# The router's exp written with tanh in the first feed forward of a macaron block

## The diff under test

In the router of the first feed forward alone, ScalarE computes t = tanh(z/2) in place of exp(z), with z the logit less the row's maximum. VectorE, in `weigh`, forms (1 + t) times the mask, 1 - t, the reciprocal of the latter, and their product, where it formed exp times the mask before. The negated maximum is halved.

```diff
-        nc.vector.tensor_scalar(self.neg[:, :], self.best[:, :, 0], -1.0, None, ALU.mult).then_inc(self.neg_ready, 1)
+        nc.vector.tensor_scalar(self.neg[:, :], self.best[:, :, 0], -1.0 if self.long_rows else -0.5, None, ALU.mult).then_inc(self.neg_ready, 1)
...
-            last = self.nc.scalar.activation(self.exp_s[:, s, :], self.logits_s[:, s, :], ACT.Exp, bias=self.neg[:, s:s + 1])
+            if self.long_rows:
+                last = self.nc.scalar.activation(self.exp_s[:, s, :], self.logits_s[:, s, :], ACT.Exp, bias=self.neg[:, s:s + 1])
+            else:
+                last = self.nc.scalar.activation(self.exp_s[:, s, :], self.logits_s[:, s, :], ACT.Tanh, bias=self.neg[:, s:s + 1], scale=0.5)
...
-        nc.vector.tensor_tensor(weight, self.exp_s[:, :, :], self.mask[:, :, :], ALU.mult).then_inc(self.weighed, 1)
+        if self.long_rows:
+            nc.vector.tensor_tensor(weight, self.exp_s[:, :, :], self.mask[:, :, :], ALU.mult).then_inc(self.weighed, 1)
+        else:
+            half_tanh, below = self.exp_s, self.rest
+            nc.vector.tensor_scalar(below[:, :, :], half_tanh[:, :, :], -1.0, 1.0, ALU.mult, ALU.add).then_inc(self.ratio, 1)
+            nc.vector.scalar_tensor_tensor(out=weight, in0=half_tanh[:, :, :], scalar=1.0, in1=self.mask[:, :, :], op0=ALU.add, op1=ALU.mult)
+            dve.wait_ge(self.ratio, 2 * r + 1)
+            nc.vector.reciprocal(below[:, :, :], below[:, :, :]).then_inc(self.ratio, 1)
+            dve.wait_ge(self.ratio, 2 * r + 2)
+            nc.vector.tensor_tensor(weight, weight, below[:, :, :], ALU.mult).then_inc(self.weighed, 1)
```

More of the change, by code:

```diff
@@ L60, in __init__ @@
         self.counted, self.weighed = s("counted"), s("weighed")
+        self.ratio = None if long_rows else s("ratio")
         self.index_ready, self.row_ready = s("index_ready"), s("row_ready")
```

## What the kernel has to compute

```python
logits = x @ gate_w.T                       # x: 4096 tokens x 128, normalised; 64 experts
probs = softmax(logits)
top_w, top_i = top_k(probs, 8)
top_w = top_w / sum(top_w)
cw = zeros((T, E)).at[arange(T)[:, None], top_i].add(top_w)
for wg, wu, wd, w_e in experts:             # F = 96
    acc += (silu(x @ wg) * (x @ wu)) @ wd * w_e[:, None]

x = x + 0.5 * ffn(layernorm(x))
x = x + attn(layernorm(x))
x = x + 0.5 * ffn(layernorm(x))
```

## Baseline

| what | before |
|---|---|
| median of three runs | 1757.08 us (1756.32 to 1758.01) |
| the profiled execution | 1761.77 us, its span 1760.0 us |
| busy, share of the span | PE 80%, PEld 64%, DVE 59%, ACT 59%, POOL 63% |
| first feed forward, 96 to 567 us | three groups of expert pairs |
| ScalarE table loads in the first 760 us | 25, of 1283 ns each |
| VectorE's product in `weigh` (L175), 128x128 | 286 ns, 16 times |
| VectorE's reciprocal (L181), 128x2 | 166 ns |

### Profiler output for the unedited kernel

One profiled execution on the slowest core, in us unless ns is written; L12 is line 12 of the kernel. 1 busy time (PEld: TensorE's weight loads), 2 busy tenths in 40 slices (PEclk: granted clock), 3 DMA queues, 4 the chain that ended last, 5 costly groups with the idle time before them and its releaser, 6 DMA issues.

```text
span 1760.0 us, 38548 instructions
## 1 busy us (share of the span) xinstructions
PE 1401.5 (80%) x9699; PEld 1131.0 (64%) x9699; DVE 1033.7 (59%) x4280; ACT 1046.5 (59%) x3169; POOL 1112.5 (63%) x1171
## 2 busy tenths in 40 slices
PE   1248989898997999999999999999467777777737
PEld 0137878887886666676666766677256666666635
DVE  4325545553443788888988898888533333333325
ACT  0028857775765777777777777777235544455520
POOL 5766735677770527676767676643657777777750
PEclk9999989998998999999999999999679999899969
DMA  9967867787886602121212121111154444444438
GB/s 376 386 211 224 245 186 217 232 245 200 227 226 178 207 19 64 57 66 59 64 59 66 57 64 59 52 40 40 62 153 136 139 134 137 134 138 139 131 112 358
DMA packets 255858, 259.59 MB, mean 147 GB/s; under 512 B 34080, under 2 KB 230816, under 8 KB 253088
## 3 DMA queue, kind: packets, MB, share of 16 engines
q1 hardware_dynamic: 212496, 166.86, 31.7%
q0 software_dynamic: 43008, 90.25, 15.6%
q10 hardware_dynamic: 144, 0.03, 0.0%
HBM read 126.45 MB, written 130.55 MB: 146 GB/s over the span
## 4 chain that ended last, share of the span: by engine, by line
PE 24%; DVE 16%; issue 10%; POOL 9%; DMA 6%; ACT 2%; SPq 1%; DVEq 0%; POOLq 0%; ACTq 0%
POOL y_rows L1324 7%; PE bank L778 5%; PE bank L766 4%; PE bank L788 4%; DMA y_rows<-ys,e_index 4%; PE bank L799 4%; DVE neg_max L974 4%; DVE prob L984 3%; PE bank L759 2%; DMA parts<-y_rows 2%; PE bank L808 2%; POOL placed_rows L195 2%; PE bank L368 1%; DVE rows_of L574 1%; DVE ctxT L992 1%
## 5 line engine op out<-in xcount | busy, mean ns | idle before, releaser
L1324 POOL DMA_INDIRECT y_rows<-ys,e_index x320 | 310.0, 969 | 112.5 <-issue 77.7
L195 POOL DMA_INDIRECT placed_group<-xr,index x256 | 246.7, 964 | 142.0 <-issue 77.0
L195 POOL DMA_INDIRECT placed_rows<-xr,index x256 | 259.7, 1015 | 117.6 <-issue 73.7
L387 DVE SCALAR_TENSOR_TENSOR z_e_h<-bank,z_xg,z_e_silu 128x96 f32<-128x96 f32 x448 | 121.3, 312 | 248.8 <-ACT z_e_silu L379 233.7
L883 ACT ACTIVATE prob<-bank,neg_max 128x256 f32<-128x256 f32 x512 | 237.0, 472 | 31.0 <-DVE neg_max L974 29.9
L368 PE MATMUL bank<-expert_s,z_e_xT 128*128 x896 | 197.0, 344 | 14.7 <-ACT z_e_xT L359 7.5
L974 DVE TENSOR_REDUCE neg_max<-bank 128x2 f32<-128x512 f32 x256 | 174.4, 682 | 27.1 <-PE bank L778 27.0
L706 POOL DMA_INDIRECT rows_of<-y_group,index_y x160 | 153.8, 962 | 46.9 <-issue 46.0
L984 DVE TENSOR_SCALAR prob<-prob,row_inv 128x256 f32<-128x256 f32 x512 | 168.2, 370 | 9.0
L891 ACT ACTIVATE probT<-bank 128x512 f32<-128x512 f32 x256 | 153.4, 599 | 31.3 <-PE bank L788 16.0
L788 PE MATMUL bank<-ident,prob 128*128 128x128 f32 x1024 | 163.6, 283 | 5.7 <-DVE prob L984 1.4
(11 more groups left out here) (238 smaller groups left out, 3214.9 us busy)
## 6 DMA issues: line engine op xcount, KB each, us to landing
z_xg<-placed_group SPq DMA_DIRECT2D x448, 96.0 KB
xg<-placed_rows SPq DMA_DIRECT2D x320, 104.0 KB
y_group<-z_ys SPq DMA_DIRECT2D x224, 128.0 KB
placed_group<-zeros SPq DMA_DIRECT2D x3, 6144.0 KB, 19.8
parts<-y_rows SPq DMA_DIRECT2D x16, 1024.0 KB, 20.6
expert_s<-in_expert_w SPq DMA_DIRECT2D x4, 2560.0 KB
placed_rows<-zeros SPq DMA_DIRECT2D x1, 6656.0 KB
y_rows<-ys,e_index POOLq DMA_INDIRECT x320
```

What stands on the lines that cost most here:

```text
L195: self.nc.gpsimd.indirect_dma_start(out=table, out_offset=bass.IndirectOffsetOnAxis(ap=self.index[:, r, s, k:k + 1], axis=0), in_=self.xr[ ...
L387: last = self.nc.vector.scalar_tensor_tensor(out=self.h_s[:, q % 2, n, :], in0=self.gate_of(q)[:, n, F:GU], scalar=self.xg[:, (2 * q + n) ...
L1324: nc.gpsimd.indirect_dma_start(out=y_rows, out_offset=bass.IndirectOffsetOnAxis(ap=e_index[:, c // IDX_GROUP % IDX_SLOTS, c % IDX_GROUP:c ...
```

## On the chip

The edit hardly moved the run time (-0.24%).

| | before | changed |
|---|---|---|
| median (15 runs each, the same chips) | 1756.48 us | 1752.33 us |
| lowest to highest | 1752.34 to 1761.97 us | 1749.13 to 1758.44 us |
| the profiled execution, its span | 1761.77 us, 1760.0 us | 1758.44 us, 1756.7 us |

The ratio of the changed kernel to the one before is 0.9976, with a 95% interval of 0.9965 to 0.9987: about 4 us faster, where 15 us were forecast. Both profiled executions happen to lie 5 to 6 us above the median of their kernel. They can be compared with each other, but not to the microsecond with the experiments' traces, so the kernel before was profiled once more, in an execution of 1757.26 us.

The account below looks back on a forecast made before the run. The prediction took the pairs to be bound by table-load stalls, with GpSimd's row placements as second limit: first border 1.5 us earlier, second 15 us, kept to the end; 1757.1 - 15 = 1742 us, range 1738 to 1750.

Parts of the forecast that it names:

- Tanh and silu share a table, 22 loads go: ScalarE, eleven router rounds between expert pairs: 22 table loads of 1.283 us go, five rounds' worth in the first group, six in the second.
- A round loses 2.5 us to its two loads: Expert pairs: the stall reaches TensorE, 2.5 us lost per router round, so 12.5 us in the first group, 15 in the second.
- VectorE takes back about 1 us, if the reciprocal costs like the product beside it, and only from the moment at which GpSimd can start: Three more 128x128 operations on VectorE, reciprocal at 0.29 us: of 2.5 us at GpSimd's start, 1.5 us are left.
- In the first phase, ahead of all pairs, VectorE's added work costs nothing: First phase: GpSimd waits there for the clearing of the table, so VectorE's extra operations cost nothing.
- GpSimd's placements hold the border between the first and the second group: First border, 243.81 us: GpSimd places 5 x 16 tiles without a gap, so it moves by 1.5 us, not 12.5.
- The pairs of the second group save 15 us, and GpSimd then holds the second border: Second border, 410.20 us: pairs alone would bring 393.7; GpSimd's 96 placements end at 392.3, loads start at 395.2, 15 us earlier.
- The third group keeps what was gained, attention is only shifted: Third group and attention: no router round in that group, so the 15 us are kept and attention is merely shifted.
- The strongest way to the other side: Tanh served from exp's table, not silu's: all 22 loads stay, VectorE's 1 us per round and later h make about 1760 us.

## Afterwards

### Why the prediction was wrong

The forecast was 1742 us, 15 us faster; measured are 4.2 us (1756.48 to 1752.33 us). The main cause: VectorE's reciprocal of 128x128 takes 946 ns and stands, in VectorE's queue, ahead of h of the next pair of expert tiles (the gated product that TensorE transposes next). It so holds up TensorE in each of the eleven router rounds that run between expert pairs. With the reciprocal replaced by a multiplication of the same shape (241 ns), and nothing else changed, the kernel took 1746.3 us. That is 6 of the 11 us that were missing, though in the traces 2.8 us of it lie behind the first feed forward, where the change does not act. The rest lies mainly in the second group, whose pairs were to save 15 us and could not: even with tanh and no added work on VectorE, the kernel took 1747.3 us, 5 us more than was forecast with the added work.

- **Tanh and silu share a table, 22 loads go**: right. Three loads are left of 25. The Trainium skill says, in "ScalarE activation tables: per-element evaluation and per-set limits", section "What a function is on this engine", that functions in different sets are one load of 1283 ns apart and functions in one set need none; the trace agrees, with 1283 ns for each load and none between tanh and silu.
- **A round loses 2.5 us to its two loads**: mis-sized. The three pairs around exp took 7.7 us before and 5.7 after, so 2.0 us. Part of the first load ran while ScalarE would have waited for VectorE's row maximum: 0.64 us of idle time stand in its place now. And part of the 7.7 us was not the loads themselves: in some rounds TensorE's granted clock fell to 0.50 (1.2 GHz) behind the stall, for 3.4 us. In the second group of the first trace before, the three pairs took 8.6 us in the three rounds with such a fall and 7.25 in the three without.
- **VectorE takes back about 1 us, if the reciprocal costs like the product beside it, and only from the moment at which GpSimd can start**: this step failed. The cost itself came out near, by luck: 1.32 us more (2.78 for 1.46 us). The reciprocal took 946 ns and not 290, but operations overlap, and with the multiplication in its place the three cost only 0.61 us. What was wrong is the path. The added work lies on the path of the pairs: h of the next pair is behind it in VectorE's queue, and the two pairs around it took 5.1 us instead of 3.5. With the three operations added to the kernel before, exp and all its table loads kept, the time rose by 14.5 us, to 1770.6. In two of the eleven rounds of the changed kernel the stall was followed by 3.4 us at half the clock, about 1.6 us lost each time (an estimate from 15 matmuls in such a stretch and 29 in the one behind it). The Trainium skill describes the reciprocal in "VectorE: DVE Perf Modes", section "First, the fixed hardware budget", as an iterated division with a repeat count of 8. The trace shows it slow, 946 against 241 ns, a ratio of 3.9; that the iteration is the reason is not shown by any run here.
- **In the first phase, ahead of all pairs, VectorE's added work costs nothing**: nearly right. The first silu came at 117.7 us, for 116.9 and 117.2 in two traces of the kernel before.
- **GpSimd's placements hold the border between the first and the second group**: right for the changed kernel, with GpSimd's start wrong. It started at 139.75 us for 139.83, not 1.5 us earlier, since the weights came as late as before; the border moved by 0.8 us. With tanh but VectorE's old single product it started at 138.11 and the border moved by 2.4 us, though the pairs were done 5.7 us earlier. In the kernel before GpSimd and the pairs arrived together: the loads followed the last store of the pairs' outputs by 1.4 us, as they did at the second border, where GpSimd was done 6.8 us ahead.
- **The pairs of the second group save 15 us, and GpSimd then holds the second border**: this failed most in size. They took 152.7 us, for 154.5 us in the trace of the kernel before that lies as far above its median, and 151.8 in the other: 2 us at most. In the changed kernel's six rounds there, exp gave back 2.0 us each against the second of these traces, the weights cost 1.8 us each, and 1.9 us were lost elsewhere or belong to the execution. With tanh and VectorE's old single product they took 145.7 us, 6 us less than 151.8: six times 1.8 us won at tanh (5.89 for 7.68), six times 0.6 us lost at the weights (4.17 for 3.59), though VectorE does no more there than before, and 1.1 us elsewhere. So of the 15 us, 4 were never to be had and 4.6 are given back as the pairs close up; what takes these 4.6 is open. It is not the wait for the stores of the outputs, which had grown to 25.9 us in that kernel (with eight buffers it was gone and the kernel took 1746.4 us, against 1747.3), nor the wait for the row maximum (with tanh one pair later it was gone, 1745.7 us), nor the clock, which was granted at 1.00 from 250 to 392 us. Nor is it GpSimd: it was done 7 us ahead of the second border in the changed kernel (400.1 for 407.5 us) and 8 us ahead in this one.
- **The third group keeps what was gained, attention is only shifted**: right. From the second border to the last silu of the first feed forward it was 147.7 and 145.6 us in the two traces before and 146.1 after; from there to the end 1202.2 and 1202.4 us before and 1203.1 after.

The strongest way to the other side was put at the table, when it lay in the queue of the engine that does the replacing, and in the price of one operation there.

### What to carry to other kernels

Before a function is rebuilt from cheaper parts on another engine, look up each part at its real shape: the reciprocal's 166 ns at 128x2 said nothing of its 946 ns at 128x128. Then look at what stands behind the new work in that engine's queue, not at the engine's share of busy time: on an engine that was 45% busy, 1.3 us more in one block cost 14.5 us over eleven rounds in the kernel with its table loads, and 5 us in the one without them, where 0.6 us more cost nothing that could be measured. A stall of an in-order engine is worth what the next limit leaves of it, and a wait in a list (25.9 us for the stores here) is no loss until a run without it is faster. And read the granted clock behind each stall: where it falls, the stall costs more than its own length.

### What the hardware showed that was not expected

- VectorE's reciprocal on 128x128 fp32: 939 to 952 ns in 16 instructions, 3.9 times a multiplication by a constant of the same shape (241 ns); at 128x2 it is 166 ns. From the two sizes, (946 - 166) / 126 = 6.2 ns for each further element of a row (an estimate from two points).
- A table load started 0.02 us after the ACTIVATE before it had ended and the next ACTIVATE 0.02 us after the load (130.26 us, 1.28 us, then exp at 131.56 us): nothing but the 1283 ns was lost on ScalarE.
- In the middle of busy pairs TensorE's granted clock fell to 0.50 for 3.4 us after a stall in which TensorE had been busy for 1.1 of 3.2 us (at 294.2 us in the changed kernel), and was back at 1.00 behind it. The kernel before had three such falls in each of its two traces, the kernel with tanh and no added work on VectorE none.
